# Filling the 77-row operands of a transformer layer with zero rows up to 128

**Profile.** The page is one execution under the profiler, slowest core; times in us unless marked ns, Lnnn a source line. Parts: engine busy times, 40 slices in busy tenths (PEclk is TensorE's granted clock), DMA queues, the critical chain, the costliest instruction groups (busy, mean ns, idle before and its releaser), DMA issues.

```text
span 1249.9 us, 19710 instructions
## 1 busy us (share of the span) xinstructions
PE 1178.3 (94%) x6136; PEld 835.9 (67%) x6136; DVE 593.8 (48%) x1301; ACT 540.3 (43%) x985; POOL 381.4 (31%) x378
## 2 busy tenths in 40 slices
PE   4798999999999999898899999999999999999995
PEld 3466444444454443687678888888888888888884
DVE  3326687877777874445383547222242223321221
ACT  3452676777767766234311336222242224222221
POOL 7230333333333422111037413222232323323221
PEclk9755899999999999899899999999999999999998
DMA  4020211212212120422125467623263332323332
GB/s 158 21 67 6 57 44 36 51 37 49 50 31 58 38 66 1 161 110 101 35 60 161 127 220 248 168 51 69 52 162 60 55 66 52 68 52 61 59 53 32
DMA packets 52103, 95.37 MB, mean 76 GB/s; under 512 B 10950, under 2 KB 11206, under 8 KB 51860
## 3 DMA queue, kind: packets, MB, share of 16 engines
q1 hardware_dynamic: 35540, 60.78, 15.5%
q0 software_dynamic: 14144, 28.99, 13.0%
q10 hardware_dynamic: 2304, 4.20, 1.3%
HBM read 49.62 MB, written 27.37 MB: 62 GB/s over the span
## 4 chain that ended last, share of the span: by engine, by line
PE 50%; DVE 1%; DMA 0%; ACT 0%; issue 0%; POOL 0%; ACTq 0%; POOLq 0%; DVEq 0%
PE e_ps_g L46 15%; PE e_ps_u L46 15%; PE e_ps_y L46 15%; PE e_ps_h L1548 2%; PE e_ps_x L1511 2%; DMA out<-shared,e_pairs 0%; POOL out L1472 0%; DVE e_hs L1653 0%; ACT L1207 0%; DVE r_eqt L1234 0%; DVE r_gts L1236 0%; DVE r_eq L1233 0%; DVE r_gt L1232 0%; DVE r_rank L1237 0%; DVE e_xl L1625 0%
## 5 line engine op out<-in xcount | busy, mean ns | idle before, releaser
L1472 POOL DMA_INDIRECT out<-shared,e_pairs x54 | 86.7, 1606 | 336.8 <-ACT shared L1569 308.7
L46 PE MATMUL e_ps_g<-W,e_xh 128*128 (+1 forms) x560 | 180.9, 404 | 2.3 <-DVE e_xl L1625 2.3
L46 PE MATMUL e_ps_y<-W,e_hh 128*128 (+1 forms) x560 | 178.2, 399 | 1.8 <-DVE e_hl L1661 1.8
L46 PE MATMUL e_ps_u<-W,e_xh 128*128 (+1 forms) x560 | 172.5, 389 | 0.0
L723 PEld LDWEIGHTS b_sc_t<-W 97*128 97x128 f32 x384 | 69.0, 191 | 137.7 <-ACT b_e L795 80.7
L1653 DVE TENSOR_TENSOR e_hs<-e_ps_u,e_sg 128x512 f32<-128x512 f32 x70 | 48.4, 691 | 230.4 <-PE e_ps_u L46 230.3
L723 PE MATMUL b_sc_t<-W 97*128 97x512 f32 (+3 forms) x384 | 146.3, 411 | 7.8 <-ACT b_e L795 4.4
L795 ACT ACTIVATE b_e<-b_sc_t 128x512 f32<-128x512 f32 (+3 forms) x256 | 119.6, 486 | 71.9 <-PE b_sc_t L723 69.2
L836 DVE CUSTOM_DVE_ANT_0 b_ring<-b_ring,mask_q 128x128 f32<-128x128 f32 (+3 forms) x256 | 119.0, 516 | 33.1 <-PE b_ring L703 32.0
L703 PE MATMUL b_ring<-W 96*128 96x512 f32 (+3 forms) x384 | 120.0, 375 | 0.5 <-issue 0.2
L46 PEld LDWEIGHTS e_ps_u<-W,e_xh 128*128 128x128 f32 x560 | 105.0, 188 | 22.1 <-issue 0.3
(11 more groups left out here) (205 smaller groups left out, 1867.6 us busy)
## 6 DMA issues: line engine op xcount, KB each, us to landing
shared<-in_w SPq DMA_DIRECT2D x14, 1024.0 KB, 7.7
W<-W SPq DMA_DIRECT2D x128, 64.0 KB, 2.0
W<-b_lo SPq DMA_DIRECT2D x128, 64.0 KB, 2.0
shared<-in_wg SPq DMA_DIRECT2D x7, 1024.0 KB, 8.5
out<-c_h SPq DMA_DIRECT2D x16, 256.0 KB, 2.1
xn<-c_xn SPq DMA_DIRECT2D x16, 256.0 KB, 2.0
shared<-out ACTq DMA_DIRECT2D x16, 256.0 KB, 3.2
out<-shared SPq DMA_DIRECT2D x16, 256.0 KB, 3.7
```

The source lines that it names most:

```text
L46: last = pe.matmul(out, l, r, start=(i == 0), stop=(i == len(terms) - 1))
L1472: pool.indirect_dma_start(out=t["out"], out_offset=bass.IndirectOffsetOnAxis(ap=pairs[:, a.at, 0:1], axis=0), in_=y[:, a.u, :], in_offset= ...
```

**Timings so far.**

- time, median of 3 runs: 1253.03 us (1251.49 to 1254.28)
- profiled execution: its own time, its span: 1251.78 us, 1249.9 us
- PE matmul busy: 1178.3 us, 94% of the span
- DVE, ACT, POOL busy: 48%, 43%, 31%
- mean granted PE clock, share of full: 0.951

**Computes.**

```python
h = (emb[x] @ W + b) * sqrt(512)                      # emb rows: 75 numbers
h = h + attention(layernorm(h), W_qkv, b_qkv, W_out, b_out)
h = h + ffn(layernorm(h), W1, Wg, W2, Ws1, Wsg, Ws2, gate_w, gate_b, biases)
```

**Change tried.** Operands that have 77 rows get 128, with zeros in the rest: `rt`, `rs`, `wq`, `wr`, `wch`, and the columns of `wct` and `only` from which `wq` is computed. The gathered rows get 128 columns, so that their transposes have 128 rows. The scaled rows overwrite the gathered ones instead of going to a second tensor. POOL's memset ahead of the gathers covers two columns per tile instead of 77; a later one zeroes columns 77 to 127, and DVE zeroes the lower half of `wch` at its start. `mxt` moves to a free part of the tensor of `w2`. Phase C goes on reading 77 rows. The core of the diff:

```diff
-        rows = sb("rows", [P, TILES, EMBX], F32)
-        rsc = sb("rsc", [P, TILES, EMBX], F32)
-        wch = sb("wch", [EMBX, 2, D], F32R)
-        wct = sb("wct", [P, 2, DC, EMBX], F32R)
+        rows = sb("rows", [P, TILES, P], F32)
+        wch = sb("wch", [P, 2, D], F32R)
+        wct = sb("wct", [P, 2, DC, P], F32R)
-        only = sb("only", [1, EMBX], F32R)
+        only = sb("only", [1, P], F32R)
...
-                pool.memset(rows[:, :, :], 1.0).then_inc(const_set, 1)
-                pool.wait_ge(const_set, 1)
+                pool.memset(rows[:, :, EMB:EMBX], 1.0).then_inc(const_set, 1)
...
-                pool.memset(rsc[:, :, :], 1.0).then_inc(const_set, 1)
+                pool.memset(rows[:, :, EMBX:P], 0.0).then_inc(const_set, 1)
...
-                        src = rows if kind == "r" else rsc
-                            mm = pe.transpose(pt[k % 2][0:EMBX, i * P:(i + 1) * P], src[:, g * QT + i, :], ident[:, :])
+                            mm = pe.transpose(pt[k % 2][:, i * P:(i + 1) * P], rows[:, g * QT + i, :], ident[:, :])
...
-                    E1 = EMB + 1
-                             [(rt[0:E1, 0, at], wch[0:E1, 0, :]), (rt[0:E1, 0, at], wch[0:E1, 1, :]),
-                              (rt[0:E1, 1, at], wch[0:E1, 0, :])]).then_inc(h_ps, 1)
+                             [(rt[:, 0, at], wch[:, 0, :]), (rt[:, 0, at], wch[:, 1, :]),
+                              (rt[:, 1, at], wch[:, 0, :])]).then_inc(h_ps, 1)
...
-                            pe.matmul(pw[j][0:EMBX, :], wct[:, a, c, :], b[:, c, w],
+                            pe.matmul(pw[j][:, :], wct[:, a, c, :], b[:, c, w],
...
-                    dve.tensor_tensor(rsc[:, at, 0:EMB + 1], rows[:, at, 0:EMB + 1],
+                    dve.tensor_tensor(rows[:, at, 0:EMB + 1], rows[:, at, 0:EMB + 1],
...
+                dve.memset(wch[P // 2:P, :, :].bitcast(F32), 0.0).then_inc(blank, 1)
...
-        keep["rs"] = room[0:EMBX, heads_room:heads_room + 2 * TOKENS].rearrange("p (r n) -> p r n", r=2)
-        keep["mxt"] = room[96:96 + HPG * QB // P, heads_room:heads_room + 2 * P].rearrange("p (k q) -> p k q", k=2)
-        keep["wq"] = room[0:EMBX, at + heads_room:at + heads_room + 6 * D].rearrange("p (r n) -> p r n", r=2)
+        keep["rs"] = room[:, heads_room:heads_room + 2 * TOKENS].rearrange("p (r n) -> p r n", r=2)
+        keep["wq"] = room[:, at + heads_room:at + heads_room + 6 * D].rearrange("p (r n) -> p r n", r=2)
...
-            keep["rt"] = sb2("rt", [EMBX, 2, TOKENS], F32R)
-            with nc.sbuf_tensor("wr", [EMBX, 2, 2 * D], F32R) as keep["wr"]:
+            keep["rt"] = sb2("rt", [P, 2, TOKENS], F32R)
+            keep["mxt"] = both[96:96 + HPG * QB // P, 0, 0:2 * P].rearrange("p (k q) -> p k q", k=2)
+            with nc.sbuf_tensor("wr", [P, 2, 2 * D], F32R) as keep["wr"]:
```

More of the change, by code:

```diff
@@ L96, in phase_a @@
         const_set = sem("const_set")
+        blank = sem("blank")
         scale_ok = sem("scale_ok")
@@ L240, in bias @@
                         w = slice(j * D, (j + 1) * D)
-                        pe.matmul(pw[j][0:EMBX, :], only[:, :], brh[:, w], start=False, stop=False)
-                        pe.matmul(pw[j][0:EMBX, :], only[:, :], brl[:, w], start=False, stop=True).then_inc(fold, 1)
+                        pe.matmul(pw[j][:, :], only[:, :], brh[:, w], start=False, stop=False)
+                        pe.matmul(pw[j][:, :], only[:, :], brl[:, w], start=False, stop=True).then_inc(fold, 1)
                 pe.wait_ge(const["made"], 1)
@@ L278, in high @@
                     else:
-                        act.activation((rt if kind == "r" else rs)[:, 0, g * GN:(g + 1) * GN], pt[k % 2][0:EMBX, :],
+                        act.activation((rt if kind == "r" else rs)[:, 0, g * GN:(g + 1) * GN], pt[k % 2][:, :],
                                        ACT.Copy).then_inc(pth_ok, 1)
@@ L295, in _ @@
                 act.wait_ge(wc_ok, 1)
+                act.wait_ge(blank, 1)
                 act.activation(wch[0:EMB + 1, 0, :], wc[0:EMB + 1, :], ACT.Copy).then_inc(wch_ok, 1)
@@ L317, in _ @@
                     act.wait_ge(fold, j + 1)
-                    act.activation(wq[:, 0, j * D:(j + 1) * D], pw[j][0:EMBX, :], ACT.Copy).then_inc(wqh_ok, 1)
+                    act.activation(wq[:, 0, j * D:(j + 1) * D], pw[j][:, :], ACT.Copy).then_inc(wqh_ok, 1)
                 high("r", 3)
@@ L335, in low @@
                         at = slice(g * GN, (g + 1) * GN)
-                        dve.tensor_tensor(dst[:, 1, at], pt[k % 2][0:EMBX, :], dst[:, 0, at].bitcast(F32),
+                        dve.tensor_tensor(dst[:, 1, at], pt[k % 2][:, :], dst[:, 0, at].bitcast(F32),
                                           ALU.subtract).then_inc(ptl_ok, 1)
@@ L383, in _ @@
                     dve.wait_ge(wqh_ok, j + 1)
-                    dve.tensor_tensor(wq[:, 1, j * D:(j + 1) * D], pw[j][0:EMBX, :],
+                    dve.tensor_tensor(wq[:, 1, j * D:(j + 1) * D], pw[j][:, :],
                                       wq[:, 0, j * D:(j + 1) * D].bitcast(F32), ALU.subtract).then_inc(wql_ok, 1)
@@ L923, in phase_c @@
 def phase_c(nc, t, keep, logits, weights):
-    heads, ident, rt, w2 = keep["q"], keep["ident"], keep["rt"], keep["w2"]
+    heads, ident, rt, w2 = keep["q"], keep["ident"], keep["rt"][0:EMBX, :, :], keep["w2"]
     wh, wl = keep["out_wh"], keep["out_wl"]
@@ L1758, in build @@
             sb2 = lambda n, s, d: c2.enter_context(nc.sbuf_tensor(n, s, d))
-            keep["rt"] = sb2("rt", [EMBX, 2, TOKENS], F32R)
-            keep["w2"] = sb2("w2", [EMBX, 2, D], F32R)
-            with nc.sbuf_tensor("wr", [EMBX, 2, 2 * D], F32R) as keep["wr"]:
+            keep["rt"] = sb2("rt", [P, 2, TOKENS], F32R)
+            both = sb2("w2", [P, 2, D], F32R)
+            keep["w2"] = both[0:EMBX, :, :]
+            keep["mxt"] = both[96:96 + HPG * QB // P, 0, 0:2 * P].rearrange("p (k q) -> p k q", k=2)
+            with nc.sbuf_tensor("wr", [P, 2, 2 * D], F32R) as keep["wr"]:
                 phase_a(nc, t, keep)
```

**Predicted.** The prediction took TensorE at its lower clock, 1.2 GHz, as the bound. Pieces 2.5 us, value and score pairs 4 to 5, first attention blocks 3 and embedding 2 made some 11 us: 1242 us, range 1234 to 1251.

**Outcome.** Change in run time: -1.1%.

The changed kernel takes 1239.37 us, the median of 4 runs (1236.72 to 1241.55), against 1252.74 us for the kernel before on the same chip (4 runs, 1251.49 to 1254.28). The ratio is 0.9892, with a 95% interval of 0.9865 to 0.9919: 13.4 us, or 1.1%, faster. The profiled execution took 1241.2 us, one of the slower two of the four, with a span of 1239.3 us, so the two traces differ by 10.6 us. The mean granted clock went from 0.951 to 0.968.

The account below looks back on a forecast made before the run.

Parts of the forecast that it names:

- the opening: Run from 63.5 us: clock rises some microseconds in; pieces gain about 2.5 us, value and score pairs 4 to 5.
- the first attention blocks: Attention blocks at 116 to 132 us: the clock should rise earlier there, gaining 3 us.
- the embedding products: First embedding groups and the last, now with 128 rows: together they give 2 us.
- The main cause: About 51 to 132 us: TensorE is bound by its 1.2 GHz clock; products filling 128 rows raise it, added rows free.
- the projected pieces: Pieces at the run's start: ScalarE's 4.4 us against 5.1 for TensorE's four groups, so about 2.5 us gained in all.
- the values that alternate with score products: Eight values alternating with eight scores: about six pairs go from 1.7 to 0.9 us, gaining 4 to 5 us.
- the scores behind them: The 24 scores behind the value and score pairs: they go on at VectorE's 0.61 us each and give nothing.
- ScalarE's copies at 4.4 us a piece: Per piece, ScalarE copies two values, one half and four tops: 0.6 + 0.6 + 0.6 + 2.57 = 4.4 us.
- the prediction's strongest counter-case: Filled rows don't raise the clock, or idle gaps at 84 to 90 us lower it: 1253 us; 0.15 for within 0.2%.
- the contrast before 26 us: Twelve 76-row embedding products, 5.49 us without pause, leave the clock; the nine 128-row products behind are followed by 1.00.
- The memsets: Start of the kernel: the shorter first memset hides behind the load of the ids.

**Why the prediction was right.**

The prediction said 1242 us, with a range of 1234 to 1251; 1239.37 us was measured, 13.4 us under the kernel before where some 11 had been forecast. (The terms of its sum add up to 11.5 to 12.5 us.) The cause was right. Of the terms, the opening agrees in its sum better than in its parts, the first attention blocks were put too low, and the embedding products did not act where they were expected to.

**The main cause** was forecast and is shown: the 128-row products bring TensorE's clock from 1.2 to 2.4 GHz, which the same products with 76 and 77 rows did not. With nothing but the rows of the products undone, and every other part of the change kept, the kernel took 1253.19 us against 1253.14 before, a ratio of 1.0004 (0.9994 to 1.0014). In its trace PE is fully busy from 70 to 80 us at a granted clock of 0.50; in the changed kernel the clock rises within 65 to 70 us. The products themselves cost the same at either row count, 1.48 us for three at the lower and 0.84 us at the upper level. The Trainium skill, "TensorE: Matmul & The Clock Gate", "Part 1: The HAM clock gate", tells the gate as one set by how busy the engine has been. Here busy time alone doesn't tell: ten fully busy microseconds of 77-row products stay at the lower level, and the measurement decides. Only 128 rows were tried, so whether fewer would do is open.

**The opening of attention: about 7 us forecast, 6.9 measured** (49.64 to 42.70 us from the first projection to the transposed maxima). The forecast split it into 2.5 us for the projected pieces and 4 to 5 for the values that alternate with score products; it was 1.3 and 5.4, and the scores behind them, bound by VectorE, gave 0.3, where nothing had been forecast.

The reason named for the small first part, ScalarE's copies at 4.4 us a piece, was not the one that set it. The copies now come 4.10 us apart, but SyncE issues eight stacking DMAs per piece, 0.63 us each, and the sixteen that the first score needs take 10.2 us as before (69.63 to 79.82 us, against 72.75 to 82.95). The first score starts 1.6 us behind the last of them in both kernels. So this part gained only the 1.3 us by which the stacking begins earlier behind the first projection, 7.9 us instead of 9.2. The prediction had left the stacking out of its sum.

ScalarE's copies did hold up the values: ScalarE is 4.88 of 5 us busy from 75 to 80 us, TensorE waits 2.4 us for it, and the clock is down until about 87 us. Idle gaps that lower the clock again were part of the prediction's strongest counter-case, there at 84 to 90 us. They cost part of the gain and not all of it, because the clock came back while values were left: four pairs of a value and a score took 0.93 us where the forecast had counted on six, and the rest comes from two pairs in which TensorE waited for ScalarE in the kernel before, 2.0 us longer than the others together. So the close agreement is in part luck. In three traces with the same filled products the opening took 40.96, 42.70 and 43.24 us, with the clock back at about 81.5, 87 and 89 us, which puts this term between 6.4 and 8.7 us.

**The first attention blocks: 3 us forecast, 4.6 measured**, 3.1 up to the first weighted sum and 1.5 behind it; that first sum still ran at the lower level in the kernel before, 1.94 against 1.06 us. With only the later units' projections back at 77 rows the kernel took 1244.94 us, 5.6 over the changed kernel's median, and the stretch up to the first weighted sum took 16.77 us as before: this term belongs to the projections between the blocks, not to the opening.

**The embedding products: 2 us forecast for the first groups and the last, which the traces don't show where it was expected.** The first projection does start 1.9 us earlier, but with all products back to 76 and 77 rows it still starts 1.5 us earlier. Over the five traces with the change it starts at 61.70, 62.15 and 62.31 us with filled embedding rows, and at 62.09 and 63.08 without them. The fold products behind the first embedding products did fall from 3.06 to 2.21 us, but TensorE then waited 1.47 us for VectorE. By the medians the embedding's rows alone are worth 2.6 us (1250.53 against 1253.14), and 3.1 us were lost when only they were undone (1242.46 against 1239.37). That supports the size; the place stays open. The step that rested on a weak reading was the contrast before 26 us, that 128-row products were "followed by 1.00". The window of the kernel before reads 1.00 already while the twelve embedding products take 5.49 us at the slow spacing, so it can't serve as the level there:

```profile
20.00:25.00 5.00, 5.00 (x14) 3.25 (x13) 0.00 (x0) 3.22 (x9) 3.78 (x5) 1.00 0.19 31
```

The durations carry that contrast: the nine fold products took 2.21 to 2.23 us in the three traces with filled embedding products ahead of them, and 3.06 to 3.76 us in the three without.

**The memsets.** The prediction gave them nothing. The first transposes do start about 0.5 us earlier (12.41 against 12.91 us), in all traces with the change; at the end nothing of it is left that can be measured.

**What the sum hid.** The trace shows 13.35 us gained up to the first output product and 2.8 lost behind it, in code that wasn't changed, so the two traces differ by 10.6 us; that 13.35 nearly equals the 13.4 of the medians is chance. Of the 2.8 us, 2.4 lie in the last three narrow gate products and the first expert products, at which the clock falls and rises. Over the six traces everything behind the first output product lasts 742.6 to 745.8 us; the output projection ahead of those gate products alone takes 80.5 to 83.1 us.

**What to carry to other kernels.**

Where TensorE is busy, but at a granted clock of 0.50, look at what the stretch multiplies: here 20 us of 77-row products without a pause stayed there, and zero rows up to 128 cost no matmul time and brought 1.1%. Count the gain by the wait that ends last in each stage, DMA issues included: here ScalarE's copies and SyncE's stacking DMAs, 5.1 us of issuing per piece, took back most of a halved matmul time, and in three traces of three a wait of 2.4 us for ScalarE was followed by the lower clock. Read the level in the durations too, for a window can show 1.00 where the products are slow.

**What the runs showed of the hardware.**

Rows of zeros were enough. In the added rows both operands are zero (except that row 76 of the embedding products holds a constant 1, which meets a zero weight), and the clock still rose.

Products of 96 rows did not raise the clock either in the one stretch that shows them alone: scores from 100 to 105 us of the kernel before, PE 4.94 of 5 us busy, stayed at 0.50. Without filled projections between the first blocks the clock rose there only behind the first weighted sums, which are 128-row products, within 5 us of their start in four traces of four. Once up, it stayed at 1.00 from 200 to 400 us in a mixture of 96-, 97- and 128-row products even with the projections at 77 rows. Whether narrow products alone would keep a level that is reached isn't shown, since that mixture holds 128-row products. One of six traces, with the embedding at 76 rows, showed 0.98 there, which stays unexplained.

With filled rows the four executions fell in two pairs, 1236.72 and 1237.53 us at a mean clock of 0.974, 1241.20 and 1241.55 us at 0.968 and 0.966, so single executions of this kernel can lie 4 us apart.
